# Tile products of a chunked delta-rule scan on eight places of the array, with fewer identity weight loads between them

## The diff under test

The sets of tile products, but for ttb, are spread over eight places: sequences 2 and 3 of a group write to a column block shifted by two heads (`ON_TOKENS`) or one (`ON_OUTPUTS`), into a second bank, and are issued alternately with sequences 0 and 1. What feeds or reads these (weights of the value, gate and output projections, decay, conv taps) is kept once more in the shifted order (`wv_far`, `wg_far`, ...). The output moves to banks 3 and 4, shared with the up products, and its qg part moves from the start of the chunk to its end, into one run of products with kend and pt. `hold()` stands once before such a run. `outputs_copied` makes TensorE wait for ScalarE's copy of the output. Some jobs change place, and x of the first group is loaded before the weights.

```diff
+KEPT = 4
+ON_TOKENS, ON_OUTPUTS = 2, 1
...
-        dense += [("qkv", r, 0, hf) for hf in range(2)] + [("router", r), ("ab", r)]
-        dense += [("qkv", r, 1, hf) for hf in range(2)]
+        small, keys = [("router", r), ("ab", r)], [("qkv", r, 1, hf) for hf in range(2)]
+        dense += [("qkv", r, 0, hf) for hf in range(2)] + (small + keys if r else keys + small)
...
-        dense += [("pairs", r, q) for q in range(4)]
+        dense += [("pairs", r, q) for q in (0, 2, 1, 3)]
...
-BANK_Y, BANK_CHAIN, BANK_O = 5, 6, 7
+BANK_Y, BANK_CHAIN = 5, 6
...
         def by_seq(b, part=0):
-            return ps[:, b, part * SEQ * VD:(part + 1) * SEQ * VD].rearrange("p (b v) -> p b v", v=VD)
+            two = ps[:, b:b + 2, part * 2 * VD:(part + 1) * 2 * VD]
+            return two.rearrange("p k (b v) -> p k b v", v=VD)
+
+        def by_two(ap):
+            return ap.rearrange("p (k b) v -> p k b v", k=2)
+
+        def taps(b4, hf):
+            if b4 >= 2 and hf:
+                return conv_far[:, (b4 - 2) * TAPS:(b4 - 1) * TAPS]
+            return vecs[:, V_CONV + TAPS * b4:V_CONV + TAPS * b4 + TAPS]
+
+        def block_of(h):
+            return slice(h % H * C, (h % H + 1) * C)
+
+        def pieces(by):
+
+            return (slice(by, H), slice(0, H - by)), (slice(0, by), slice(H - by, H))
+
+        def rows(s):
+            return slice(s.start * C, s.stop * C)
...
+            def load(g):
+                sp.dma_start(xin[:], x[g * N:(g + 1) * N, :].rearrange("(t p) d -> p t d", p=P)) \
+                    .then_inc(x_loaded.sem, 16)
+
+            load(0)
...
             def delta_copy(p, c):
                 act.wait_ge(d_full.sem, d_full.at(p, c + 1))
-                act.activation(delta[:], by_seq(*D), ACT.Copy).then_inc(d_ready.sem, 1)
+                act.activation(by_two(delta[:]), by_seq(*D), ACT.Copy).then_inc(d_ready.sem, 1)
 
             def o_copy(p, c):
                 act.wait_ge(o_full.sem, o_full.at(p, c + 1))
-                act.activation(bseq(o, c), by_seq(BANK_O), ACT.Copy).then_inc(o_ready.sem, 1)
+                act.activation(by_two(bseq(o, c)), by_seq(BANKS_U[0]), ACT.Copy).then_inc(o_ready.sem, 1)
 
             def o_squares(p, c):
                 act.wait_ge(o_ready.sem, o_ready.at(p, c + 1))
-                act.activation(bseq(on, c), bseq(o, c), ACT.Square, scale=VD ** -0.5).then_inc(osq_ready.sem, 1)
+                if p or c >= KEPT:
+                    act.wait_ge(oT_ready.sem, oT_ready.at(p, c + 1 - KEPT))
+                act.activation(on[:, c % KEPT], bseq(o, c), ACT.Square, scale=VD ** -0.5).then_inc(osq_ready.sem, 1)
 
             def norm2(p):
...
                 for c in range(NC_SEQ):
+                    if c and c != 3:
+                        gelu(r, 2 * c - 1)
                     if p is not None:
                         delta_copy(p, c)
-                    if c and c != 3:
-                        gelu(r, 2 * c - 1)
                     if c != 3:
                         gelu(r, 2 * c)
                     early(p, g, c)
...
             def convolve(g, b4, link):
 
                 dve.wait_ge(*copied(g, "qkv", b4, 0))
                 dve.wait_ge(*copied(g, "qkv", b4, 1))
                 cv = conv[:, b4, :].rearrange("p (s t) -> p s t", t=T)
+                runs = (slice(0, SEQ),) if b4 < 2 else (slice(0, SEQ // 2), slice(SEQ // 2, SEQ))
                 for i in range(PAD):
-                    w = vecs[:, V_CONV + TAPS * b4 + i:V_CONV + TAPS * b4 + i + 1]
-                    ins = dve.scalar_tensor_tensor(out=cv, in0=raw[b4][:, :, i:i + T], scalar=w, in1=cv,
-                                                   op0=ALU.mult, op1=ALU.add)
+                    for hf, s in enumerate(runs):
+                        ins = dve.scalar_tensor_tensor(out=cv[:, s, :], in0=raw[b4][:, s, i:i + T],
+                                                       scalar=taps(b4, hf)[:, i:i + 1], in1=cv[:, s, :],
+                                                       op0=ALU.mult, op1=ALU.add)
                     if i < PAD - 1:
                         link(ins)
                 ins.then_inc(conv_ready.sem, 1)
...
                 link(dve.scalar_tensor_tensor(out=zsp[:], in0=zab[:, :, 0:H], scalar=0.0, in1=zln[:],
                                               op0=ALU.max, op1=ALU.add))
...
             statistics(0)
+            weights()
...
-            def heads(n, out_bank, width, lhs, rhs, start, stop, at_=0):
-
-                lo = at_ * SEQ * VD + n * width
+            def heads(n, out_bank, width, lhs, rhs, start, stop, by=0):
+
+                lo = n * width
                 for h in range(H):
-                    r = slice(h * C, (h + 1) * C)
-                    ins = pe.matmul(ps[r, out_bank, lo:lo + width], lhs(r), rhs(r),
+                    r = block_of(h)
+                    ins = pe.matmul(ps[block_of(h + by), out_bank, lo:lo + width], lhs(r), rhs(r),
                                     start=start, stop=stop, skip_group_check=True)
                 return ins
 
+            def sequences(first_bank, part, lhs, rhs, by, first, last):
+
+                for n in range(2):
+                    for k in range(2):
+                        b = 2 * k + n
+                        ins = heads(2 * part + n, first_bank + k, VD, lambda r: lhs(r, b), lambda r: rhs(r, b),
+                                    first(n), last, by % H if k else 0)
+                return ins
+
+            def always(n):
+                return True
+
+            def never(n):
+                return False
+
             def project(g, b4):
-                for hf in range(2):
-                    one(g, ("qkv", b4, hf), wproj[:, b4 * P:(b4 + 1) * P], half(hn, hf))
+                if not g and b4 == 2:
...
+                    w = wv_far[:, b4 - 2, :] if b4 >= 2 and hf else wproj[:, b4 * P:(b4 + 1) * P]
+                    one(g, ("qkv", b4, hf), w, half(hn, hf))
...
-            def pairs(g, quarters):
+                    one(g, (name, hf), weights[hf], half(mc, hf))
+
+            def pairs(g, q):
 
                 pe.wait_ge(kq_ready.sem, kq_ready.at(g, 2))
-                for q in quarters:
-                    pe.wait_ge(*room(g, "pairs", q))
-                    hold()
-                    for n in range(8):
-                        cols = slice((8 * q + n) * C, (8 * q + n + 1) * C)
-                        ins = heads(n, bank_at[("pairs", g, q)][0], 2 * C, lambda r: conv[r, 1, cols],
-                                    lambda r: conv[r, 0:2, cols], True, True)
-                    ins.then_inc(filled(g, "pairs", q), 1)
+                for far in (0, 2):
+                    pe.wait_ge(*room(g, "pairs", q + far))
+                hold()
+                for n in range(8):
+                    for far in (0, 2):
+                        cols = slice((8 * (q + far) + n) * C, (8 * (q + far) + n + 1) * C)
+                        ins = heads(n, bank_at[("pairs", g, q + far)][0], 2 * C, lambda r: conv[r, 1, cols],
+                                    lambda r: conv[r, 0:2, cols], True, True, ON_TOKENS if far else 0)
+                        if n == 7:
+                            ins.then_inc(filled(g, "pairs", q + far), 1)
 
...
             def chunk_first(p, c):
 
                 if c == 0:
-                    if p:
-                        pe.wait_ge(s_ready.sem, s_ready.at(p, 0))
-                        pe.wait_ge(o_ready.sem, o_ready.at(p, 0))
                     pe.wait_ge(scaled_ready.sem, scaled_ready.at(p, 3))
                 pe.wait_ge(s_ready.sem, s_ready.at(p, c + 1))
                 hold()
-                for b in range(SEQ):
-                    ins = heads(b, BANK_CHAIN, VD, lambda r: kg[r, b * NC_SEQ + c, :],
-                                lambda r: state[r, b, :], True, True)
-                ins.then_inc(ks_full.sem, 1)
-                if c:
-                    pe.wait_ge(o_ready.sem, o_ready.at(p, c))
-                    hold()
-                for b in range(SEQ):
-                    heads(b, BANK_O, VD, lambda r: qg[r, b * NC_SEQ + c, :], lambda r: state[r, b, :],
-                          b == 0, False)
+                sequences(BANK_CHAIN, 0, lambda r, b: kg[r, b * NC_SEQ + c, :], lambda r, b: state[r, b, :],
+                          ON_TOKENS, always, True).then_inc(ks_full.sem, 1)
 
             def chunk_middle(p, c):
 
...
                 if c == 0:
                     pe.wait_ge(ttb_ready.sem, ttb_ready.at(p, 1))
                 hold()
-                for b in range(SEQ):
-                    ins = heads(b, BANK_CHAIN, VD, lambda r: ttb[r, b * NC_SEQ + c, :],
-                                lambda r: resid[r, b, :], True, True, at_=1)
-                ins.then_inc(d_full.sem, 1)
+                sequences(BANK_CHAIN, 1, lambda r, b: ttb[r, b * NC_SEQ + c, :], lambda r, b: resid[r, b, :],
+                          0, always, True).then_inc(d_full.sem, 1)
 
             def chunk_last(p, c):
+
```

(122 more changed lines are left out.)

49 lines of the change are left out of this document (23 added, 26 removed).

## The computation

```python
def step(S, inp):                                   # the recurrence of one token
    q_t, k_t, v_t, g_t, b_t = inp
    S = S * jnp.exp(g_t)[..., None, None]
    kv = jnp.einsum('bhk,bhkv->bhv', k_t, S)
    delta = (v_t - kv) * b_t[..., None]
    S = S + k_t[..., :, None] * delta[..., None, :]
    o = jnp.einsum('bhk,bhkv->bhv', q_t, S)
    return (S, o)
...
q, k, v = (_causal_conv_silu(h @ W, w) for W, w in ((Wq, cq), (Wk, ck), (Wv, cv)))
q, k = _l2norm(q) * Kd ** (-0.5), _l2norm(k)
o = _rmsnorm(scan(step)(q, k, v, g, beta), o_norm_w) * jax.nn.silu(h @ Wg)
x = x + o @ Wo
...
up_r = jnp.einsum('th,reh->tre', xt, routed_up)     # 16 routed experts (top 4), 2 shared
routed = jnp.einsum('tre,rhe->th', gelu(up_r) * gate[:, :, None], routed_down)
```

## Where the time went without the edit

| | before |
|---|---|
| median of 3 runs | 1033.43 us (1023.41 to 1033.86) |
| profiled execution, its own time | 1028.91 us |
| span of the profile, granted TensorE clock | 1027.1 us, 0.942 |
| TensorE matmul / weight load busy | 888.4 us (86%) / 637.9 us (62%) |
| VectorE / ScalarE / GpSimd busy | 742.8 us (72%) / 603.2 us (59%) / 298.6 us (29%) |

### Its profile

One profiled execution on the slowest core, in us unless ns is written; L12 is line 12 of the kernel. 1 busy time (PEld: TensorE's weight loads), 2 busy tenths in 40 slices (PEclk: granted clock), 3 DMA queues, 4 the chain that ended last, 5 costly groups with the idle time before them and its releaser, 6 DMA issues.

```text
span 1027.1 us, 43085 instructions
## 1 busy us (share of the span) xinstructions
PE 888.4 (86%) x19112; PEld 637.9 (62%) x19456; DVE 742.8 (72%) x1827; ACT 603.2 (59%) x1071; POOL 298.6 (29%) x380
## 2 busy tenths in 40 slices
PE   1676899899989999999999999989989899888864
PEld 1444576566666676666676676667676676666662
DVE  1476667788779777888789777878779586895351
ACT  3655577366946587466946687456946478223422
POOL 1040013332244213432244213342244123241241
PEclk9888899999999989999999989999999899987996
DMA  3115121331134021441134021431135011430100
GB/s 105 41 63 109 40 74 36 95 96 34 53 88 127 22 73 36 116 96 33 54 97 126 14 74 39 123 84 34 53 86 129 21 54 31 110 105 5 42 24 20
DMA packets 116936, 68.37 MB, mean 67 GB/s; under 512 B 71952, under 2 KB 97808, under 8 KB 116752
## 3 DMA queue, kind: packets, MB, share of 16 engines
q1 hardware_dynamic: 116752, 65.62, 23.5%
HBM read 52.49 MB, written 13.11 MB: 64 GB/s over the span
## 4 chain that ended last, share of the span: by engine, by line
PE 54%; DVE 21%; ACT 12%; issue 7%; DMA 4%; POOL 1%; SPq 1%; POOLq 0%; DVEq 0%; ACTq 0%
PE ps L1307 19%; PE ps L1326 19%; PE ps L1455 8%; DVE conv L935 4%; DVE raw L1218 3%; DVE raw L1219 3%; PE ps L1313 3%; PE ps L1514 2%; ACT raw L827 2%; DMA rl<-scratch_a_dram 2%; ACT conv L648 2%; PE ps L1359 2%; DVE vtok L1135 1%; DVE hid L1148 1%; DMA scratch_a_dram<-raw 1%
## 5 line engine op out<-in xcount | busy, mean ns | idle before, releaser
L1455 PEld LDWEIGHTS ps<-wdown,hid 128*128 128x128 f32 x1152 | 154.8, 203 | 51.5 <-issue 35.2
L1455 PE MATMUL ps<-wdown,hid 128*128 128x128 f32 x1152 | 166.2, 291 | 9.0 <-DVE hid L1148 8.5
L1307 PE MATMUL ps<-xnT,wup 128*128 128x512 f32 x288 | 161.6, 644 | 10.1 <-ACT raw L837 5.4
L552 POOL TENSOR_TENSOR og<-og,ogate 128x128 f32<-128x128 f32 x128 | 88.9, 715 | 147.5 <-DVE og L1179 147.5
L935 DVE SCALAR_TENSOR_TENSOR conv<-raw,vecs,conv 128x1024 f32<-128x1024 f32 x96 | 124.1, 1292 | 9.2 <-ACT conv L648 7.0
L813 ACT ACTIVATE delta<-ps 128x256 f32<-128x256 f32 x64 | 24.4, 380 | 180.0 <-PE ps L1326 180.0
L522 POOL TENSOR_TENSOR omr<-oms,small 128x4 f32<-128x4 f32 x64 | 24.2, 378 | 353.0 <-DVE oms L1172 353.0
L1307 PE MATMUL ps<-hn,wproj 128*128 128x512 f32 x192 | 104.9, 665 | 6.1 <-DVE hn L1067 3.2
L800 ACT ACTIVATE hid<-ps 128x512 f32<-128x512 f32 x144 | 81.0, 597 | 34.8 <-PE ps L1307 34.4
L1148 DVE TENSOR_TENSOR hid<-hid,gates 128x512 f32<-128x512 f32 x128 | 91.0, 717 | 12.3 <-ACT hid L800 12.0
L1319 PEld LDWEIGHTS <-ident_b 128*128 128x128 bf16 x344 | 35.1, 102 | 104.3 <-issue 33.5
(11 more groups left out here) (152 smaller groups left out, 1904.9 us busy)
## 6 DMA issues: line engine op xcount, KB each, us to landing
gates<-scratch_gate_dram SPq DMA_DIRECT2D x256, 128.0 KB, 2.9
xin<-in_x_dram SPq DMA_DIRECT2D x8, 512.0 KB, 4.6
xres<-in_x_dram SPq DMA_DIRECT2D x8, 512.0 KB, 4.8
scratch_a_dram<-raw SPq DMA_DIRECT2D x8, 512.0 KB, 3.1
rl<-scratch_a_dram SPq DMA_DIRECT2D x32, 128.0 KB, 3.5
scratch_t_dram<-raw SPq DMA_DIRECT2D x8, 512.0 KB, 3.1
rl<-scratch_t_dram SPq DMA_DIRECT2D x32, 128.0 KB, 3.5
out_dram<-xres SPq DMA_DIRECT2D x8, 512.0 KB, 3.9
```

Of the source, the lines that this page charges most:

```text
L552: ins = pool.tensor_tensor(bchunk(og, v2, c), bchunk(og, v2, c), bchunk(ogate, v2, c), ALU.mult)
L1307: pe.matmul(bank(g, *job), lhs, rhs, start=True, stop=True).then_inc(filled(g, *job), 1)
L1455: ins = pe.matmul(ps[:, BANK_Y, t * P:(t + 1) * P], h[:, t * P:(t + 1) * P], wdown[:, m, :], start=(m == 0 and t == 0), stop=(m == BLKS - ...
```

## A guess before measuring

The prediction took TensorE to mostly bound a round. Savings of 16 (identity loads), 38 (eight places) and 5 us (start), less 25 us for the copy wait, made 34 us less: 999 us, range 950 to 1028.

## Measured

Run time went up by 3.1%.

The changed kernel took 1063.22 us (median of 4 runs, 1059.20 to 1066.71) against 1031.59 us before: a ratio of 1.0314, 95% interval 1.0268 to 1.0361. It is slower by about 32 us. On another chip the same pair gave 1.0258 (1.0181 to 1.0334).

The account below looks back on a forecast made before the run.

Parts of the forecast that it names:

- Eight places, 38 us less: Tile products of scan and pairs: eight places at once save about 0.12 us per set, 320 sets, 38 us.
- a floor of 0.33 us: Small tile products: issue of 32 records takes at least about 0.33 us, from merges at 0.66 us for 64.
- Identity loads, 16 us less: Scan and pairs: 56 and 16 identity weight loads dropped, about 0.22 us each, 16 us saved.
- Copy wait, 25 us more: Outputs in feed-forward banks: TensorE waits for ScalarE's copy, about 3 us a round, 8 rounds, 25 us added.
- its rival: Places sharing 32 rows cannot stream together: 38 us lost, copy and gelu waits stay, about 1045 us; slower by over 1% 0.13.
- The start, 5 us less: Kernel start: loading x before the weights may give 5 us.

## Afterwards

### Why the prediction was wrong

The forecast was 999 us, faster by 34 us, from four terms; the kernel took 1063 us, slower by 32 us. The main cause is the new order of TensorE's work: put into the kernel before, on four places, with qg (the state's part of the output) at the end of the chunk and waits for ScalarE's gelu and copy, it alone took 1057.5 against 1036.2 us beside it, 21 us more (ratio 1.0201, interval 1.0121 to 1.0281). The eight places, which were to pay for it, gave nothing: the changed kernel took 1061.3 us on that chip.

- **Eight places, 38 us less: the step that failed.** The forecast took TensorE to bound most of a round, and so put the array time that eight places save on the end one for one. That the places stream together was right: these sets were busy for 167 us, and for 207 us with both column shifts set to 0, which puts them on four places with all else kept. But with the shifts at 0 the kernel took 1056.5 us, not 1100. In the kernel before, with half of the columns left out, 48 us less array time gave about 11 us, and TensorE's wait for VectorE's residual (the input of the ttb set) rose from 10.5 to 26.7 us. On eight places the saved time came back in two ways: the other matmuls took 29 us more (25 of them the up and down products) at a clock of 0.904 instead of 0.947, and TensorE idled 19 us more.
- **The 38 us as a size.** That it matches the 40 us is in part luck. The forecast counted 0.12 us for every set of 32 records, where its own readings, 0.47 less a floor of 0.33 us, give 0.14 (45 us in all). Measured by busy time, the sets with the state (kg and qg) saved 0.18 and 0.20 us each time, the pairs 0.10, the sets with delta (kend and pt) 0.08 and 0.07; and 0.33 us was no floor, as kend started 0.26 us after qg.
- **The clock.** The forecast took it as fixed. All runs on eight places, with the copy waits or without, had a mean clock of 0.892 to 0.909; with the shifts at 0, with or without the copy waits, 0.929 to 0.947. That makes about 204 us at half clock against 112 us, by 2 x (1 - clock) x span of the profiled runs. The clock fell 37 times on eight places and 19 times on four. Six falls of either came with TensorE busy throughout the 4 us ahead, at the router's and gates' products of 16 and 8 columns; the added ones all had idle time there. That the idle time is what lowered the clock is not shown: no run separates it from the eight places themselves.
- **Identity loads, 16 us less.** The 56 in the scan could only go because qg moved next to kend (the product that makes the new state), and that move alone made the kernel before 12 us slower (interval 3 to 25 us): TensorE then waited 25.6 us for VectorE's residual instead of 10.5. The term counted the saved loads and missed that qg was the filling of a wait.
- **Copy wait, 25 us more.** Alone in the kernel before it cost 23 us, as forecast. It does not add up with the rest: with qg moved and the gelu wait already there, adding it raised the ratio from 1.0130 to 1.0201, and taking it out of the changed kernel gave 7 us against its first measurement and 1 us against a later one, the waits for the residual and for issue (idle time for which the profile shows no releaser) growing instead. Neither of these two steps is clear of the noise.
- **The gelu wait**, which the forecast named only in its rival, showed as 25 us of idle time and did not change the time measurably (with qg moved, the ratio to the kernel before was 1.0130 with this wait and 1.0132 without it).
- **The start, 5 us less.** The first residual of the scan came at 121.95 instead of 125.88 us: 4 us, about as forecast.

Left open: what exactly ends a round when array time is taken away. The grown wait for the residual points at VectorE, which was busy for 93 us of a full round of 115 us before the change, but no run has a faster VectorE.

### What to carry to other kernels

Before time saved on an engine is put into a sum, ask what that engine will do with it: if the chain passes through other engines in the same stretch, the saved time can turn into waiting, and here TensorE's clock was lower where it waited more often. A product that looks badly placed may be the filling of a wait; moving it is to be priced by the wait that it uncovers. And waits that are each dear alone don't have to add up; only the end time of the whole order tells.

### What the runs showed of the hardware

Sets of 32x32 products get through faster when each row block is used with two column blocks: on eight places the next start came after 0.26 us (qg to kend) and 0.38 us (kg to an up product), on four after 0.47 us (kend to pt) and 0.57 us (qg to an up product). And the same program, but for the column shifts, got a lower granted clock in every run on eight places, 0.892 to 0.909 against 0.929 to 0.947 on four; why is open. In all three traces compared (before, changed, and changed on four places) the clock also fell 6 or 7 times with TensorE shown as busy throughout, at or just behind products of 16 and 8 columns.
